# The first block of pair products finished tile by tile in a recommendation tower

## What was changed

Field 16, the last of block 0, is multiplied for tile 0 and tile 1 in two instructions: tile 0's after bit 3 of the late choices, tile 1's after bit 2. Behind the lookups TensorE runs ten constant matmuls in the place of five. VectorE no longer halves the terms of tile 1's block 2, so its `turn` has 16 matmuls in the place of 8. On TensorE tile 0's layer 3 goes behind the `turn` of tile 1's last block, and on ScalarE that block's copy goes ahead of the copy of tile 0's result.

```diff
-VECTOR_SUMS = {(1, 2): 2, (1, 3): 16}
+VECTOR_SUMS = {(1, 3): 16}
 WARM_UP = 6
-WARM_LOOKED = 5
+WARM_LOOKED = 10
...
-        PAIR_STEPS = [(m, 0, T) for m in range(1, bounds[0])]
+        FIRST_TURNED = last_field(0)
+        PAIR_STEPS = [(m, 0, T) for m in range(1, FIRST_TURNED)]
+        PAIR_STEPS += [(FIRST_TURNED, t, t + 1) for t in range(T)]
+        PAIR_STEPS += [(m, 0, T) for m in range(FIRST_TURNED + 1, bounds[0])]
...
-            while (step := next(steps))[0] < last_field(0):
+            while (step := next(steps))[0] < FIRST_TURNED:
                 multiply(*step)
             for bit in choice_bits(EARLY_ROUNDS):
                 for r in range(EARLY_ROUNDS, len(rounds)):
                     choose(r, bit)
+
+                if bit == 3:
+                    multiply(*step)
                 if bit == 2:
-                    multiply(*step)
+                    multiply(*next(steps))
...
+            turn(done + len(REST) - 1)
             layer_3(0, bank(4)[0:1, 2 * P:3 * P], *[(h2_by["scalar"], N2)] * N2)
-            turn(done + len(REST) - 1)
             pe.wait_ge(feat_ready, done + len(REST))
             layer_1(1, LAST)
...
-            for i in range(done + 1, len(TURNS) - 1):
+            for i in range(done + 1, len(TURNS)):
                 keep_feat(i)
             act.wait_ge(sums3, 1)
             nc.scalar.copy(y[:, 0:P], bank(4)[0:1, 2 * P:3 * P]).then_inc(y_ready, 1)
-            keep_feat(len(TURNS) - 1)
```

## The computation

```python
def reference(dense_ctx, ids, tbl_0, ..., tbl_31, W_top1, b_top1, W_top2, b_top2, W_top3):
    e = jnp.stack([tbl_0[ids[:, 0]], ..., tbl_31[ids[:, 31]]], axis=1)    # 2048 x 32 x 16, float32
    z = jnp.sum(e[:, row, :] * e[:, col, :], axis=2)                      # the 496 pairs row < col
    h = jnp.concatenate([z, dense_ctx], axis=1)                           # 2048 x 512
    h = jnp.maximum(h @ W_top1 + b_top1, 0.0)                             # 512 x 512
    h = jnp.maximum(h @ W_top2 + b_top2, 0.0)                             # 512 x 256
    return h @ W_top3                                                     # 256 x 1
```

## Where the time went without the edit

| | before |
|---|---|
| time of the profiled execution | 58.13 us |
| its span, slowest core (all cores 55.2 to 56.0) | 56.0 us |
| TensorE matmul busy | 46.2 us (82%) |
| VectorE busy | 35.8 us (64%) |
| ScalarE busy | 17.6 us (31%) |
| GpSimd busy | 38.0 us (68%) |
| chain that ended last: GpSimd / TensorE / DMA / issue / VectorE | 58 / 14 / 10 / 7 / 3% |
| mean granted TensorE clock by core | 0.908 to 0.970 |

### One profiled run, no edit

One profiled execution on the slowest core, in us unless ns is written; L12 is line 12 of the kernel. 1 busy time (PEld: TensorE's weight loads), 2 busy tenths in 40 slices (PEclk: granted clock), 3 DMA queues, 4 the chain that ended last, 5 costly groups with the idle time before them and its releaser, 6 DMA issues.

```text
span 56.0 us, 886 instructions; the slowest of 8 cores (55.2 to 56.0 us)
## 1 busy us (share of the span) xinstructions
PE 46.2 (82%) x315; PEld 39.1 (70%) x315; DVE 35.8 (64%) x77; ACT 17.6 (31%) x45; POOL 38.0 (68%) x53
## 2 busy tenths in 40 slices
PE   4956599999999992008999999999999669979960
PEld 2304387997787950008999999999999469939910
DVE  1059900279599975968199999999552999925100
ACT  1905955418969600002110101010101801434040
POOL 2029988888899888898888988888977880000000
PEclk9999955799999999965555999999999999999999
DMA  0858999999610100010010000001000000000000
GB/s 0 68 32 219 241 281 331 317 319 285 151 3 6 18 6 6 0 6 6 6 12 2 4 6 6 6 6 17 0 6 6 6 6 6 0 0 0 0 0 0
DMA packets 2955, 3.35 MB, mean 60 GB/s; under 512 B 707, under 2 KB 2056, under 8 KB 2952
## 3 DMA queue, kind: packets, MB, share of 16 engines
q1 hardware_dynamic: 2100, 3.07, 20.9%
q0 software_dynamic: 832, 0.21, 5.3%
q10 hardware_dynamic: 20, 0.02, 0.1%
HBM read 3.30 MB, written 0.00 MB: 59 GB/s over the span
## 4 chain that ended last, share of the span: by engine, by line
POOL 58%; PE 14%; DMA 10%; issue 7%; DVE 3%; ACT 2%; POOLq 2%
POOL emb L261 38%; POOL spacer L273 19%; PE wide L473 7%; DMA cols_i<-in_ids_cols 5%; DMA emb<-in_tbl,cols_i 5%; PE wide L467 4%; DVE prod L326 2%; PE turned L458 2%; POOLq L112 2%; DVE prod L316 1%; PE wide L480 1%; PE turned L480 1%; ACT h L618 1%; ACT feat L575 0%; ACT y L621 0%
## 5 line engine op out<-in xcount | busy, mean ns | idle before, releaser
L261 POOL DMA_INDIRECT emb<-in_tbl,cols_i x26 | 27.0, 1039 | 7.3 <-issue 4.4
L316 DVE TENSOR_TENSOR prod<-emb 128x320 f32<-128x320 f32 (+24 forms) x43 | 21.8, 541 | 6.2 <-DMA emb<-in_tbl,cols_i 4.7
L458 PE MATMUL turned<-consts_sb,prod 128*128 128x128 f32 x72 | 11.5, 329 | 5.1 <-DVE prod L316 4.0
L458 PEld LDWEIGHTS turned<-consts_sb,prod 128*128 128x128 f32 x72 | 11.0, 207 | 5.8 <-DVE prod L316 4.5
L414 PE MATMUL wide<-tbl_sb,onehot 128*128 128x128 f32 (+1 forms) x76 | 12.2, 318 | 0.7 <-DMA tbl_sb<-in_small_tbl 0.7
L414 PEld LDWEIGHTS wide<-tbl_sb,onehot 128*128 128x128 f32 x76 | 10.8, 212 | 2.1 <-issue 1.0
L273 POOL MEMSET spacer<- 128x448 f32 x22 | 10.8, 489 | 0.0
L307 DVE COPY_PREDICATED wide<-bits,wide 128x128 f32<-128x128 int32 (+7 forms) x17 | 7.1, 450 | 5.0 <-PE wide L414 4.9
L467 PE MATMUL wide<-feat,w_sb 128*128 128x128 f32 x64 | 8.4, 277 | 0.4 <-ACT feat L575 0.4
L467 PEld LDWEIGHTS wide<-feat,w_sb 128*128 128x128 f32 x64 | 7.7, 192 | 0.5 <-ACT feat L575 0.5
L575 ACT COPY feat<-turned 128x128 f32<-128x128 f32 (+1 forms) x6 | 1.6, 266 | 11.3 <-PE turned L458 11.3
(11 more groups left out here) (36 smaller groups left out, 20.4 us busy)
## 6 DMA issues: line engine op xcount, KB each, us to landing
w_sb<-in_w SPq DMA_DIRECT2D x1, 1024.0 KB, 10.1
tbl_sb<-in_small_tbl SPq DMA_DIRECT2D x2, 256.0 KB, 5.2
w_sb<-in_w SPq DMA_DIRECT2D x1, 512.0 KB, 10.9
tbl_sb<-in_small_tbl SPq DMA_DIRECT2D x1, 480.0 KB, 6.6
emb<-in_tbl,cols_i POOLq DMA_INDIRECT x26, 2.5
tbl_sb<-in_small_tbl SPq DMA_DIRECT2D x1, 192.0 KB, 5.8
tbl_sb<-in_small_tbl SPq DMA_DIRECT2D x1, 160.0 KB, 6.6
consts_sb<-in_consts SPq DMA_DIRECT2D x1, 69.5 KB, 3.6
```

What stands on the lines that cost most here:

```text
L261: nc.gpsimd.indirect_dma_start(out=emb[:, t, LARGE_PLACE[f] * D:(LARGE_PLACE[f] + 1) * D], out_offset=None, in_=tables[f], in_offset=bass. ...
L316: return nc.vector.tensor_tensor(prod[:, t0:t1, r:r + m, :], a, b, ALU.mult)
L458: last = nc.tensor.matmul(into[0:rows, 0:P], src[:, d, :] if terms > 1 else summed[:, :], ident, is_transpose=True, start=(d == 0), stop=( ...
```

## Forecast, written ahead of the run

Bounds: field 28's transfer (about 43.3 us) with VectorE's work behind it, and TensorE from block 1 on. Half clock delays TensorE 2.5 us; the last layer 1 starts near 51.6 instead of 50.33, 1.2 us later: 59.4 us, range 57.6 to 60.2.

## On the chip

Run time went up by 1.9%.

The changed kernel takes 59.37 us (median of 4 runs, 59.02 to 59.69) against 58.27 us (median of 4): 1.0186 times the time before, with a 95% interval of 1.0154 to 1.0219. It is slower by 1.1 us. Medians are of all runs; the ratios leave out runs that lie clearly above the others of the same kernel, and in the experiments they are taken against 19 runs of the kernel before that were made beside them (median 58.39 us).

What follows compares the result with a forecast made beforehand.

Steps and rivals of the forecast that it cites:

- The pause: TensorE, ahead of block 1: block 0 starts near 24 us, so the idle time moves there, about 3.5 us.
- The price of half clock: TensorE from block 1 on, worst core: 5 us of work at half clock, a delay of 2.5 us.
- The other side: TensorE's clock stays up, or falls only briefly, ahead of block 1: 57.7 us; faster by over 0.5% had 0.27.
- the eight matmuls added to tile 1's block 2: TensorE, tile 1's block 2: about 0.9 us added, mostly filling its 1.34 us wait for the halving.
- the new place of layer 3 and its copy: End of the kernel: layer 3 and the small copy leave the last block's path, gaining 0.2 us or so.
- all eight cores lose their clock: Kernel before, behind the wait ahead of block 0: every core falls to half clock, for 3.3 to 6.8 us.

## Looking back

### Why the prediction was right, and which steps missed

**The main cause.** The changed kernel is slower, 59.37 against 58.27 us, because TensorE's idle time moved from ahead of block 0 to ahead of block 1, where the fall of its clock hits work that nothing can hide. On the slowest core the pause is 3.88 us, the granted clock goes from 1.00 to 0.50 in it, and block 1's 16 matmuls take 3.65 us in the place of 2.05. With twelve constant matmuls in that pause and nothing else altered, the clock stayed at 1.00 from 32 to 38 us on all eight cores and the kernel took 57.78 us.

**The pause.** The prediction said that the idle time ahead of block 0 would move ahead of block 1: it let block 0 start near 24 us, end with layer 1 of tile 0 near 28.5, and wait until 32 for products that depend on transfers. Core 0 shows 23.49, 28.26 and 32.14 us. The products that block 1 waits for did not move: the multiplications from field 17 on started at 27.80 us, behind a transfer, against 27.85 on the slowest core before.

**The price of half clock.** The prediction put 5 us of work at half clock on the worst core, so 2.5 us of delay, with tile 0 done at 46.5 us and the last layer 1 at 51.6. Measured were 5.8 us of work, 2.72 us of delay (against core 5, which kept the clock), 46.55 and 51.77 us. One term of that sum was not written down: 46.5 us and the 4.5 us for block 2, layer 2 and layer 1 make 51.0, and the last `turn` and tile 0's layer 3 that stand ahead of the last layer 1 took 0.73 us more (51.04 to 51.77). That the forecast of 59.4 us lies 0.03 us from the median is luck: the last layer 1 started 1.44 us later than on core 6 before, where 1.2 were forecast, and the medians lie 1.1 us apart. The Trainium skill, in "TensorE: Matmul & The Clock Gate", section "HAM oscillation — how this bites in real kernels", describes this pattern, a wait for data that lets the clock fall so that the next burst starts at 1.2 GHz, and prices it at half of the time spent there. The trace agrees: on core 0 the rows give 0.50 from 31.1 to 37.96 us, of which 5.8 us were work; that gives an estimate of 2.9 us by that rule, against 2.72 measured.

**The other side.** For a kernel whose clock stays up through the new pause the prediction gave 57.7 us. With the pause filled the kernel took 57.78, 0.9884 times the time before (0.984 to 0.9928).

**What was mis-sized: the later part of the change.** The prediction put the eight matmuls added to tile 1's block 2 at 0.9 us, which would mostly take up the 1.34 us that TensorE had spare, and the new place of layer 3 and its copy at a gain of 0.2 us or so. With the first part of the change alone (field 16 tile by tile and ten constant matmuls, but still halving and in the old order) the kernel took 59.28 us, which these few runs cannot tell from the 59.37 with all of it. Core 0, whose block 1 took 3.65 us in both, shows two terms behind this. From block 2 to layer 2 it needed 1.81 us with 16 matmuls and 0.90 with eight, so the matmuls cost 0.91 us. From the start of the layer 1 behind layer 2 to the start of the last one it needed 1.63 us in the new order and 2.19 in the old one, so the order gave 0.56 us back, more than twice what was forecast. What is left is 0.35 us on this core. With the later part alone, put into the kernel before, the time was 57.71 us, 0.9903 times the time before (0.9865 to 0.9941). There the matmuls fill TensorE's wait for the halving; they cost time where the fall of the clock has already made TensorE late.

**What missed: not every core.** The prediction read from the kernel before that all eight cores lose their clock behind the pause ahead of block 0, and carried this over to the new pause. Two of the eight cores of the changed kernel, 5 and 7, kept it through 2.96 us and ended with a span of 54.6 us, while core 1 lost it after 2.51 us. The time is that of the slowest core, and the sum was made for the worst one, so this changed nothing in it.

**Why the parts do not add up.** The earlier part alone costs 1.66%, the later alone gains 0.97%, and both together cost 1.86%, not 0.7%. The later part takes the halving off VectorE, and the halving holds TensorE up only while TensorE is on time. Before the change TensorE waited for it, 1.34 us on core 6. With the earlier part alone core 5, which kept its clock, waited 1.02 us for it, and the seven cores that lost their clock did not wait. On core 0 of the changed kernel VectorE's last sum ended at 48.22 us and TensorE took it up at 51.04.

**What stays open.** The tile-by-tile products and the ten constant matmuls were not run apart, so how much each of them contributes to moving the pause is not settled. That keeping the clock through block 0 brings nothing that can be seen is shown: with the pause filled 57.78 us, with block 0 left at its old place and half clock 57.71. Open is also why ScalarE begins the outputs of layer 1 about a microsecond late on some cores; with the first part alone this held TensorE up by 0.53 us on the slowest core, and core 0, without it, was 0.1 us shorter.

### What to carry to other kernels

Before work on TensorE is started earlier, look at what comes behind it: if that waits for data at a fixed time, the idle time only moves, and the fall of the clock moves with it, to where there may be no slack. A fall is harmless where the engine waits again afterwards (block 0 at 5.47 us, 57.71 us in all) and costs about half of the time of the work done in it where that work follows without a gap (2.72 us for 5.8 us). If an early start is wanted, fill the pause behind it as well as the one ahead of it, and measure it against leaving the start where it was: here 57.78 against 57.71 us, so the early start gained nothing.

### What the runs showed of the hardware that was not expected

The length of a pause does not settle alone whether a core loses its clock: 2.51 us were enough on core 1 of the changed kernel and 2.96 us were not on cores 5 and 7, in one execution of one program. The moment of the fall is not tied to the work either. On cores 0 and 3 block 0 started at 23.49 and 23.55 us and the pause ended at 32.14 and 32.34, yet on core 0 the clock fell at about 31.1 us, 1 us ahead of block 1, and on core 3 at about 33.1 us, when block 1 had been running for 0.8 us (each worked out from a window's mean clock, 0.56 from 31 to 32 us and 0.55 from 33 to 34). The Trainium skill, "TensorE: Matmul & The Clock Gate", section "What's actually happening", says that the monitor of the clock runs free and is not restarted by the kernel; these two cores, whose falls lie 2 us apart, agree with it.
